# GpSimd takes the first of three additions that join each token tile's results

### Which function is being tuned?

```python
topk_weight = topk_weight * ROUTED_SCALE                       # 4 experts of 16 per token
g = jnp.einsum('th,nfh->ntf', hidden, gate_w)
u = jnp.einsum('th,nfh->ntf', hidden, up_w)
act = jax.nn.silu(g) * u
routed = jnp.einsum('ntf,nhf,tn->th', act, down_w, weight_matrix)
out = routed + _swiglu(hidden, sh_gate_w, sh_up_w, sh_down_w)
...
x = x + gb * ffn(h)
```

### What does the change do?

The first addition of each tile (128 partitions by 512 numbers) moves from VectorE's stream into GpSimd's, behind GpSimd's last scatter, with the wait for the load. VectorE waits for it by the semaphore `s_c1`, which the addition raised before as well. The loads, the ring and the order of the rest stay.

```diff
             for j in range(FT + 4):
                 places(Tile(0, j), j)
 
+            for t in range(NT):
+                y_ = yc[:, t % 4, :]
+                pool.wait_ge(s_yl[t % 4], 16 * (t // 4) + 16)
+                g.tensor_tensor(y_[:, 0:2 * D], y_[:, 0:2 * D], y_[:, 2 * D:4 * D], ALU.add).then_inc(s_c1, 1)
+
...
             def add_routed(t):
                 y_ = yc[:, t % 4, :]
-                dve.wait_ge(s_yl[t % 4], 16 * (t // 4) + 16)
-                v.tensor_tensor(y_[:, 0:2 * D], y_[:, 0:2 * D], y_[:, 2 * D:4 * D], ALU.add).then_inc(s_c1, 1)
                 dve.wait_ge(s_c1, t + 1)
                 v.tensor_tensor(y_[:, 0:D], y_[:, 0:D], y_[:, D:2 * D], ALU.add).then_inc(s_c2, 1)
```

### Where does the old version spend its time?

How to read it: one execution, slowest core, us unless ns; L and a number is a source line. 1 busy time by engine, 2 the same in 40 slices (tenths; PEclk the granted TensorE clock), 3 DMA queues, 4 the chain that set the end, 5 groups by cost and what they waited for, 6 DMA issues and landing times.

```text
span 449.4 us, 10429 instructions
## 1 busy us (share of the span) xinstructions
PE 365.7 (81%) x2750; PEld 269.6 (60%) x2751; DVE 265.0 (59%) x878; ACT 227.7 (51%) x580; POOL 237.5 (53%) x420
## 2 busy tenths in 40 slices
PE   1889899998899998869797689899999989999300
PEld 1776566665566665436575477778777877776200
DVE  3327866569877989652665424454444544453886
ACT  1133577776667675542732246566556655561100
POOL 1113124565357756877777317776768577773000
PEclk9999999999999999985888969999999999999655
DMA  8833520000012211222126734544455454502995
GB/s 264 310 134 106 173 62 20 22 23 29 13 42 74 76 59 60 89 93 79 69 104 217 234 102 139 163 150 133 134 153 160 126 155 148 161 12 72 311 340 210
DMA packets 35239, 56.44 MB, mean 126 GB/s; under 512 B 6969, under 2 KB 26240, under 8 KB 35200
## 3 DMA queue, kind: packets, MB, share of 16 engines
q1 hardware_dynamic: 28288, 38.13, 26.9%
q0 software_dynamic: 6912, 17.84, 11.0%
HBM read 32.36 MB, written 24.53 MB: 127 GB/s over the span
## 4 chain that ended last, share of the span: by engine, by line
PE 61%; DVE 12%; issue 8%; ACT 8%; POOL 5%; DMA 4%; SPq 1%; POOLq 0%; DVEq 0%; ACTq 0%
PE bank L1551 16%; PE bank L1567 8%; PE bank L1541 4%; PE bank L1257 4%; PE bank L1381 4%; PE bank L1297 3%; POOL tokens_by_expert L567 3%; ACT scratch L1117 3%; PE bank L1282 2%; DMA w_f<-results_by_token 2%; PE bank L1560 2%; DVE w_f L981 2%; PE bank L1305 2%; PE bank L1413 2%; ACT ot L1135 2%
## 5 line engine op out<-in xcount | busy, mean ns | idle before, releaser
L596 POOL DMA_INDIRECT results_by_token<-scratch,isel x80 | 78.6, 982 | 49.1 <-DVE scratch L973 27.3
L1167 ACT ACTIVATE qt<-bank,mod_cols 128x128 f32<-128x128 f32 x160 | 64.5, 454 | 52.3 <-PE bank L1541 52.1
L1551 PE MATMUL bank<-w_f,qt 128*128 x320 | 85.6, 391 | 1.2 <-ACT qt L1167 0.7
L567 POOL DMA_INDIRECT tokens_by_expert<-zrow,idx x64 | 63.6, 994 | 18.2 <-issue 16.5
L959 DVE TENSOR_TENSOR qt<-qt,bank 128x128 f32<-128x128 f32 x80 | 23.0, 288 | 78.2 <-ACT qt L1175 78.2
L1551 PEld LDWEIGHTS bank<-w_f,qt 128*128 128x128 f32 x320 | 55.9, 195 | 7.6 <-issue 2.2
L1567 PE MATMUL bank<-w_f,qt 128*128 x160 | 47.9, 382 | 0.0
L692 DVE TENSOR_REDUCE mx<-bank 128x4 f32<-128x512 f32 x64 | 39.7, 682 | 8.0 <-PE bank L1257 7.6
L535 POOL TENSOR_TENSOR qk_s<-scratch 128x320 f32<-128x320 f32 x16 | 14.4, 897 | 55.8 <-DVE scratch L875 55.7
L1541 PE MATMUL bank<-cf_s,xt 128*128 128x128 f32 x160 | 31.7, 282 | 10.1 <-issue 10.1
L508 POOL TENSOR_TENSOR pw_out<-pw_in,cf_s 128x3 f32<-128x3 f32 x21 | 18.8, 896 | 39.3 <-issue 19.0
(11 more groups left out here) (194 smaller groups left out, 739.7 us busy)
## 6 DMA issues: line engine op xcount, KB each, us to landing
xt<-tokens_by_expert SPq DMA_DIRECT2D x80, 144.0 KB, 2.2
w_f<-results_by_token SPq DMA_DIRECT2D x16, 512.0 KB, 5.3
w_f<-in_wbig SPq DMA_DIRECT2D x16, 432.0 KB, 5.2
tokens_by_expert<-zpad SPq DMA_DIRECT2D x17, 144.0 KB, 2.5
x_all<-in_x SPq DMA_DIRECT2D x16, 128.0 KB, 3.1
out<-x_all SPq DMA_DIRECT2D x16, 128.0 KB, 3.7
results_by_token<-scratch,isel POOLq DMA_INDIRECT x80
scratch<-in_wmod SPq DMA_DIRECT2D x2, 512.0 KB, 6.4
```

The costliest lines, as they stand in the source:

```text
L567: g.indirect_dma_start(out=z_dram, out_offset=bass.IndirectOffsetOnAxis(ap=idx[:, n, k:k + 1], axis=0), in_=zrow[:, n, :], in_offset=None) ...
L596: g.indirect_dma_start(out=y_dram, out_offset=bass.IndirectOffsetOnAxis(ap=isel[:, i:i + 1], axis=0), in_=fy[:, i % 4, :], in_offset=None, ...
L1167: a.activation(ht[:, i, k, :], banks[BK_FT + i][:, P * k:P * (k + 1)], ACT.Identity, bias=mod_cols[:, k:k + 1], scale=mod_cols[:, 2 + k:3 ...
L1551: last = mm(banks[BK_FG + i][:, 0:2 * F], ht[:, i, k, :], w_f[:, bass.ds(offs[0][t.d % UN] + (2 * GU + 2 * F * k), 2 * F)], start=(k == 0) ...
```

### How long did it take before?

| | |
|---|---|
| time, median of 3 | 452.71 us |
| the profiled execution, its time | 451.23 us |
| its span | 449.4 us |
| busy in the span: PE, DVE, ACT, POOL | 365.7, 265.0, 227.7, 237.5 us |
| last stage, first results loaded to last addition done | 415.94 to 447.28 us |
| DVE's start of the first addition of tiles 0, 4, 8, 12, 15 | 415.96, 424.03, 432.09, 441.12, 445.68 us |
| DVE busy, 416 to 444 us | 23.31 of 28 us |
| POOL busy, 412 to 449.4 us | 0 us |
| results loads: number, KB, median from issue to landing | 16, 512 KB, 5.3 us |
| output stores: number, KB, median from issue to landing | 16, 128 KB, 3.7 us |

### Faster or slower?

The edit cost 1.4% of the run time.

The changed kernel took 458.66 us, the median of 4 runs (457.84 to 459.25), where the kernel before took 452.23 us (451.43 to 452.93; 4 runs, one more than the three above) on the same chip. The ratio is 1.0142 with a 95% interval of 1.0116 to 1.0167: 6.4 us slower, clear of the noise.

A forecast was written before the change was run, and what follows sets the result against it. Loads set when the last tile can start, with VectorE behind them at the end. 1.5 us gained at the end less 0.6 us for later loads gave 0.9 us gain: 451.8 us, range 450.3 to 453.8 us.

The forecast's parts named there:

- VectorE's remaining 0.9 us per tile: Last stage: VectorE's two remaining additions take 0.9 us per tile, bringing tiles 12 to 15 from 441.12 to 444.8 us.
- a little slower beside each other: Last stage: VectorE and GpSimd slow each other slightly, named as part of the way to 454 us without its own price.
- strongest counter-case: Last stage: the ring's round trip, not the DMA rate, paces loads; 2 us and more reaches tile 15, 454 us; slower: 0.21.
- The gain at the end: Tile 15 lands near 443.5 us and ends near 445.8 us instead of 447.29 us: 1.5 us gained if loads land as before.
- later loads: Ring: buffers held 2.2 us, not 1.55 us, delay successors' loads, at most 2 us over three turns; 0.6 us charged, an estimate.
- The fear of the ring: Last stage's loads: each longer-held buffer issues its successor's load 0.6 us later; if the ring paces loads, 2 us and more at tile 15.

### Why was the prediction wrong?

The prediction was 451.8 us, faster by 0.9 us, with 453.8 us as the upper bound; the kernel took 458.66 us, 6.4 us more than before. The main cause is twofold. While GpSimd's addition reads SBUF, the memory on the chip that holds the tiles, a VectorE addition with both inputs in SBUF that comes second stands still until GpSimd's has ended, 1.37 to 1.52 us in place of 0.42 us, eight times in the profile. And DRAIN, the instruction that closes GpSimd's stream and ends 6.6 us after GpSimd's last other instruction, was moved from the start of the last stage (417.5 us) to the end of the kernel (455.8 us), 3.6 us past everything else.

- *The step "VectorE's remaining 0.9 us per tile" failed.* It took the two remaining additions at the length they had with GpSimd idle. In the changed kernel they took 1.34 us in the mean (21.5 us for sixteen tiles). With GpSimd writing elsewhere for 1.16 us (a memset) instead of adding, they took 0.85 us, and the last addition came 4.8 us earlier. With the old code and twelve GpSimd additions merely beside it, on data that nobody uses, the kernel lost 9.2 us. The prediction named "a little slower beside each other" within its strongest counter-case and gave it no price of its own; 452.7 us, less 1.5 us, plus 2 us, left some 0.8 us for it up to its 454 us. The Trainium skill, SBUF — State Buffer, section "Who interferes with whom", has the rule: "A DVE instruction with two SBUF inputs contends with a GpSimd instruction that reads SBUF, not with one that only writes it", and a DVE instruction with at most one SBUF input does not contend with GpSimd. By the Trainium skill, SBUF — State Buffer, section "Summary: rules for kernel authors", the second to issue is blocked fully until the first finishes. This case's traces agree: 1.37 to 1.52 us for VectorE's addition behind GpSimd's, 0.42 us beside a memset, and 0.68 us for the one instruction that ran wholly inside a GpSimd addition with an input in PSUM, the memory that takes TensorE's results.
- *A term was missing: the end of GpSimd's stream.* The sum ended with the last addition and the 2 us of its store. Moving any instruction to the end of GpSimd's stream moves its DRAIN as well. A copy of 0.18 us at the end of the otherwise unchanged kernel cost 4.6 us. In the changed kernel the tail grew from 2.1 to 5.8 us.
- *The gain at the end was there.* The prediction had 1.5 us for it, less 0.6 us for later loads. With the memset in place of the addition the last addition came 1.5 us earlier than before the change, counted from the issue of the first load. That the figures agree is luck. 0.9 us of it is the shorter way from tile 15's landing to its end (3.05 us before, 2.13 us there); the other 0.6 us is an earlier landing, and two profiles of the same stage, without and with a tiny GpSimd copy behind it, differ by as much (32.1 and 31.5 us to that landing, 35.2 and 34.3 us to the last addition). The prediction got its 1.5 us by reading the landing off the DMA slices as 443.5 us; by the trace's semaphore events it was 444.2 us, and its own sum would then have given 0.8 us. The two losses outweigh the gain more than five times over.
- *The fear of the ring was not borne out in its size.* The strongest counter-case was that a buffer held 0.6 us longer would bring tile 15's load 2 us later. With the memset it is held 0.5 us longer, and tile 15 landed 31.6 us after the first issue, against 32.1 and 31.5 us in the two profiles of the old stage. Some tenths of a us stay possible. In the changed kernel it landed after 35.8 us, but there the blocked additions had lengthened the hold, to about 3.2 us or more in nine of the sixteen tiles (five before).
- *What each part cost.* In the profiles, from the first issue: 1.5 us gained, 4.8 us lost to blocked additions and what they delay, 3.7 us lost to the drain, 7.0 us in all; the stage began 0.4 us earlier, which leaves the 6.6 us between the spans. These terms are differences of the same three profiles, so they add up by themselves and prove nothing; the check is in the times. By the ratios, the memset run puts the blocked additions at 3.8 us (6.4 less 2.6 us), with about 1.6 us of uncertainty either way from the two intervals. The tiny copy behind the unchanged kernel puts the drain at 4.6 us there. With the memset for twelve tiles and VectorE adding in the last four, so that no addition is blocked and the drain is hidden, the kernel took 451.43 us against 451.84 us for the kernel before (ratio 0.9997, 0.9976 to 1.0018).

The memset runs leave the first addition out, so they price the blocking but are no version of the kernel. What the DRAIN waits for was not tested; that it comes from this kernel's many scatters through GpSimd's queue, long ago as they are, stays possible, as every kernel run here has them.

### What carries over to other kernels?

An idle GpSimd is no free helper for VectorE: before moving an addition to it, look at what VectorE does at the same time, and price each of its instructions with two SBUF inputs as waiting for GpSimd's to end wherever that one reads SBUF and comes first. Then look at where GpSimd's stream ended before, and add its closing drain (6.6 us here) behind the new last instruction; if less than that follows on the critical path, the difference is paid. A VectorE group whose mean has grown from 0.42 to 0.72 us with no change in its code is the sign to look for, and a span that goes on for 4 us after the last DMA is the other.

### What did the runs show of the hardware?

- GpSimd's closing DRAIN ended 6.6 us after GpSimd's last instruction in all seven kernels profiled, whether that was a scatter, an addition of 128x512, a memset of 128x1280 or a copy of 128x1. SyncE's DRAIN took 13 ns and VectorE's 0.46 to 0.47 us.
- A blocked VectorE addition of 128x256 ends 0.27 to 0.29 us after GpSimd's addition, so it does not run at a lower rate beside it: the 1.37 to 1.52 us are its wait and the rest of its own work, and the profile books both as busy. With GpSimd's additions beside the old code, blocked VectorE instructions of 128x512 (0.69 us alone) ended 0.55 us after GpSimd's.
- It works the same way in both directions. Where VectorE's addition came first, GpSimd's (1.26 us alone) ended 1.12 us after VectorE's, and took up to 1.54 us in the changed kernel. In all three pairs the second ends 0.14 us sooner behind the first than its own length alone.
- GpSimd's memset of 128x1280 numbers took 1.16 us and disturbed no VectorE addition, although both write to SBUF.
